# Sequence mixer of a decoder: decays from differences of running sums instead of spread logarithms

## What was changed

The logarithms of the 16 heads are copied side by side into a tile `cum` of 128 columns: each twice, as a high and a low part, and all of it again with the sign turned (`decay_logs`). One fp32r product with `upto` makes the running sums of all columns (`running`). ScalarE takes the high part of the sums, VectorE the low part (`low_cum`), and ScalarE makes two forms of the result, one with ones in half of the rows for the stationary side, and one for the moving side (`shape_cum`). VectorE spreads the second over four heads in 64 partitions (`spread_cum`). `decay` is then one product per group, 512 columns wide, whose contraction (67 or 128 rows) holds the high and low parts of both sums. Three further rows, made once (`hide_before`, `hide_columns`), put a large negative number on blocks that lie on the wrong side of the diagonal; `weigh_pair` clips what is left at 1 and masks it. `dt` is made without its low part, and C has one buffer instead of two.

```diff
-        bc = ph.ring("bc", 2, [P, 2 * DS])
+        bs, cs = ph.ring("bs", 2, [P, DS]), ph.one("cs", [P, DS])
         sq = ph.ring("sq", 2, [P, 4])
-        dt = ph.ring("dt", 2, [P, 4, NH])
-        dth = ph.ring("dth", 2, [P, NH], F32R)
+        dt = ph.ring("dt", 2, [P, 3, NH])
+        cum = ph.one("cum", [P, P], F32R)
+        cum_s = ph.ring("cum_s", 2, [P, P], F32R)
...
-        da_hi, da_lo = (ph.ring(n, 4, [P, HG // 2, P], F32R) for n in ("da_hi", "da_lo"))
+        cum_h = ph.ring("cum_h", NG, [P, HG, P], F32R)
...
@@ -207,6 +214,20 @@
 
         def group_of(i):
             return min(i, 1) if i < TPB else i // TPB + 1
+        far_rows, head_rows = (slice(P // 2, P // 2 + 3), slice(0, 3)), (slice(0, P // 2), slice(P // 2, P))
+        def decay_rows(q):
+            return slice(0, P if q // 2 else P // 2 + 3)
+        def by_half(ap):
+            return ap.rearrange("p (g v k s h) -> p s g v k h", g=2, v=2, k=2, s=2)
...
-                w.wait_ge("dt_step", 6 * m + 6)
-                da = dt[m % 2][:, 2, :]
-                e.matmul(bank[:, 0:NH], upto[:], da, start=True, stop=True)
-                e.matmul(bank[:, NH:2 * NH], beyond[:], da, start=True, stop=True)
-                e.matmul(bank[:, 2 * NH:3 * NH], ones[:], da, start=True, stop=True).then_inc(sig("sums_done"), 1)
+                w.wait_ge("mixer_consts", 1)
+                w.wait_ge("dt_step", 7 * m + 4)
+                logs = dt[m % 2][:, 2, :]
+                e.matmul(bank[:, 0:NH], upto_r[:].bitcast(F32), logs, start=True, stop=True)
+                e.matmul(bank[:, NH:2 * NH], beyond[:], logs, start=True, stop=True)
+                e.matmul(bank[:, 2 * NH:3 * NH], ones[:].broadcast_to([P, P]), logs, start=True, stop=True).then_inc(
+                    sig("sums_done"), 1)
+            def running(i):
+                bank = banks.claim(w, ("cum", i), "cum_lo", i + 1)
+                w.wait_ge("mixer_consts", 1)
+                w.wait_ge("dt_step", 7 * i + 7)
+                e.matmul(bank[:, 0:P], cum[:], upto_r[:], start=True, stop=True).then_inc(sig("cum_done"), 1)
 
...
@@ -430,14 +462,12 @@
             def decay(m, q):
                 G = NG * m + q
                 bank = banks.claim(w, ("decay", G), "decay_exp", G + 1)
-                w.wait_ge("mixer_consts", 1)
-                w.wait_ge("da_hi", G + 1)
-                w.wait_ge("da_lo", G + 1)
-                for k in range(2):
-                    n = (2 * G + k) % 4
-                    made = product(bank[:, k * 2 * P:(k + 1) * 2 * P],
-                                   [(beyond_r[:], half[n][:].rearrange("p a b -> p (a b)")) for half in (da_hi, da_lo)])
-                made.then_inc(sig("decay_summed"), 1)
+                w.wait_ge("far_rows", 17)
+                w.wait_ge("cum_shaped", 2 * m + 2)
+                w.wait_ge("cum_spread", G + 1)
+                rows = decay_rows(q)
+                e.matmul(bank[:], cum_s[q // 2][rows, :], cum_h[q][rows].rearrange("p a b -> p (a b)"), start=True,
+                         stop=True).then_inc(sig("decay_summed"), 1)
 
             def off_product(m, n):
                 if m % TPB == 0:
...
@@ -521,6 +552,7 @@
                 if mix:
                     decay(m, 3)
                 if new:
+                    running(i)
                     project(i, 4)
                 if mix:
                     off_product(m, 1)
...
             def mask_pair(m):
-                w.wait_ge("consts", 6)
+                w.wait_ge("mixer_consts", 1)
                 w.wait_ge("pair_done", m + 1)
-                e.tensor_tensor(cb[:], banks.of["pair", m][:, 0:P], upto[:], ALU.mult).then_inc(sig("cb_ready"), 1)
-
-            def spread_hi(m, q):
-                G = NG * m + q
-                w.wait_ge("dt_step", 6 * m + 6)
-                if G >= 2:
-                    w.wait_ge("decay_summed", G - 1)
-                for k in range(2):
-                    h = q * HG + k * HG // 2
-                    made = e.tensor_tensor(
-                        da_hi[(2 * G + k) % 4][:], upto[:].unsqueeze(1).broadcast_to([P, HG // 2, P]),
-                        dth[m % 2][:, h:h + HG // 2].bitcast(F32).unsqueeze(2).broadcast_to([P, HG // 2, P]),
-                        ALU.mult)
-                made.then_inc(sig("da_hi"), 1)
+                e.tensor_tensor(cb[:], banks.of["pair", m][:, 0:P], upto_r[:].bitcast(F32), ALU.mult).then_inc(sig("cb_ready"), 1)
+            def low_cum(i):
+                w.wait_ge("cum_hi", i + 1)
+                for first in (P // 4, 3 * P // 4):
+                    rows = slice(first, first + P // 4)
+                    made = e.tensor_tensor(cum[rows, :], banks.of["cum", i][rows, 0:P], cum[rows, :].bitcast(F32),
+                                           ALU.subtract)
+                made.then_inc(sig("cum_lo"), 1)
+            def spread_cum(i, q):
+                rows, first = head_rows[q // 2], q % 2 * HG
+                w.wait_ge("cum_shaped", 2 * i + 2)
+                if i:
+                    w.wait_ge("decay_summed", NG * (i - 1) + q + 1)
+                e.tensor_tensor(cum_h[q][rows], cum[rows, :].bitcast(F32).unsqueeze(1).broadcast_to([P // 2, HG, P]),
+                                eye_h[rows, first:first + HG].unsqueeze(2).broadcast_to([P // 2, HG, P]),
+                                ALU.mult).then_inc(sig("cum_spread"), 1)
 
             def weigh_pair(m, q):
                 G = NG * m + q
                 w.wait_ge("decay_exp", G + 1)
                 w.wait_ge("cb_ready", m + 1)
...
@@ -951,6 +985,14 @@
             low_piece(0)
             scale_un(0)
             low_uT(0)
+            w.wait_ge("consts", 8)
+            e.tensor_copy(upto_r[:], upto[:]).then_inc(sig("mixer_consts"), 1)
+            e.tensor_reduce(eye_h[:], ident[:].rearrange("p (b h) -> p h b", h=NH // 2), AX.X, ALU.add)
+            e.tensor_reduce(band[:], ident[:].rearrange("p (b h) -> p b h", h=NH // 2), AX.X, ALU.add).then_inc(
+                sig("mixer_consts"), 1)
+            w.wait_ge("mixer_consts", 2)
+            e.tensor_reduce(signs[:], band[:].rearrange("p (b s) -> p s b", s=2), AX.X, ALU.add).then_inc(
+                sig("mixer_consts"), 1)
...
             scale_un(1)
             low_piece(4)
             low_uT(1)
-            w.wait_ge("consts", 8)
-            e.tensor_copy(beyond_r[:], beyond[:]).then_inc(sig("mixer_consts"), 1)
             w.wait_ge("small_loaded", 80)
             e.tensor_tensor(bcw[:], bw[:], cw[:], ALU.mult).then_inc(sig("mixer_consts"), 1)
             gate_z(0, 0)
-            spread_hi(0, 0)
-            spread_hi(0, 1)
             gate_z(0, 1)
+            low_cum(0)
             for i in range(1, NT + 2):
                 m, k = i - 1, i - 2
                 new, mix, old = i < NT, m < NT, 0 <= k
@@ -976,18 +1015,19 @@
                     normal(i + 1)
                 if mix:
                     turned_bc(m)
+                if i == 1:
...
                     scale_bc(i)
                 if mix:
                     mask_pair(m)
-                    spread_hi(m, 2)
                 if i + 1 < NT:
                     scale_un(i + 1)
                 if mix:
                     weigh_pair(m, 0)
                     weigh_pair(m, 1)
-                    spread_hi(m, 3)
                 if i == 1:
                     low_piece(5)
                 if old:
...
@@ -1003,6 +1043,8 @@
                     gate_z(i, 0)
                 if mix:
                     weigh_pair(m, 3)
+                if new:
+                    low_cum(i)
                 if old:
                     low_yT(k, 1)
                 if new:
@@ -1011,11 +1053,15 @@
                     low_piece(6)
                 if mix:
                     scale_off(m, 1)
+                if new:
+                    spread_cum(i, 0)
+                    spread_cum(i, 1)
+                if mix:
                     gate_y(m, 1)
                     decay_state(m)
                 if new:
-                    spread_hi(i, 0)
-                    spread_hi(i, 1)
+                    spread_cum(i, 2)
+                    spread_cum(i, 3)
                 if i + 3 < NT and (i + 3) % TPB == 0:
                     a_stats((i + 3) // TPB + 1)
                 if old:
...
@@ -1514,18 +1560,18 @@
             def square_bc(i):
                 bank = banks.of["proj0", i, 0]
                 w.wait_ge("projected", 5 * i + 1)
+                if i:
+                    w.wait_ge("bc_turned", i)
                 if i >= 2:
-                    w.wait_ge("bc_scaled", i - 1)
-                    w.wait_ge("bc_turned", i - 1)
                     w.wait_ge("state_done", 2 * state_count(i - 2))
                 for n in range(2):
-                    made = e.activation(bc[i % 2][:, n * DS:(n + 1) * DS], bank[:, n * DS:(n + 1) * DS], ACT.Square,
+                    made = e.activation(bc_half(i, n)[:], bank[:, n * DS:(n + 1) * DS], ACT.Square,
```

(135 more changed lines are left out.)

18 lines of the change are left out of this document (5 added, 13 removed).

## What the kernel has to compute

```python
def segsum(x):
    # entry [i,j] = sum x[j+1..i]; -inf above diag
    T = x.shape[-1]
    xx = jnp.broadcast_to(x[..., :, None], x.shape + (T,))
    xx = jnp.where(jnp.tril(jnp.ones((T, T), dtype=bool), -1), xx, 0.0)
    s = jnp.cumsum(xx, axis=-2)
    return jnp.where(jnp.tril(jnp.ones((T, T), dtype=bool), 0), s, -jnp.inf)

dA = jax.nn.softplus(dt + dt_bias) * -jnp.exp(A_log)
L = jnp.exp(segsum(A))
Y_diag = jnp.einsum('bclhn,bcshn,bhcls,bcshp->bclhp', C, B, L, x)
```

## The kernel as it stood

| what | value |
|---|---|
| median of three runs | 1166.65 us |
| the profiled execution's own time | 1164.48 us |
| its span in the profile | 1162.6 us |
| TensorE busy (PE) | 1053.4 us, 91% |
| VectorE busy (DVE) | 878.3 us, 76% |
| ScalarE busy (ACT) | 583.0 us, 50% |
| GpSimd busy (POOL) | 542.4 us, 47% |
| mean granted TensorE clock | 0.972 |

### Profiler output for the unedited kernel

The page is one execution under the profiler, slowest core; times in us unless marked ns, Lnnn a source line. Parts: engine busy times, 40 slices in busy tenths (PEclk is TensorE's granted clock), DMA queues, the critical chain, the costliest instruction groups (busy, mean ns, idle before and its releaser), DMA issues.

```text
span 1162.6 us, 15116 instructions
## 1 busy us (share of the span) xinstructions
PE 1053.4 (91%) x5006; PEld 762.8 (66%) x5006; DVE 878.3 (76%) x1644; ACT 583.0 (50%) x1137; POOL 542.4 (47%) x822
## 2 busy tenths in 40 slices
PE   5889999999999999869999779997779999999796
PEld 3768888888888888644555467765556566666342
DVE  5778867886788677725776558866779999999974
ACT  4633343334333433135555547663557877787662
POOL 4465536553655345524777313204644554545420
PEclk9899999999999999989999979998989999999899
DMA  8200000000000000153110025510001112112123
GB/s 301 81 1 1 1 1 2 1 1 1 1 1 1 1 1 1 37 189 135 75 37 1 1 109 190 172 56 0 1 6 22 39 27 46 33 33 46 31 53 87
DMA packets 48428, 52.94 MB, mean 46 GB/s; under 512 B 34528, under 2 KB 35552, under 8 KB 46048
## 3 DMA queue, kind: packets, MB, share of 16 engines
q1 hardware_dynamic: 48352, 51.99, 14.2%
HBM read 39.92 MB, written 4.19 MB: 38 GB/s over the span
## 4 chain that ended last, share of the span: by engine, by line
PE 49%; DVE 18%; POOL 15%; issue 11%; ACT 5%; DMA 1%; DVEq 0%; POOLq 0%; ACTq 0%
PE bank L382 39%; PE bank L458 3%; PE bank L390 3%; POOL pv L2233 2%; POOL wq L2149 1%; DVE at L1313 1%; PE bank L449 1%; DVE o L1343 1%; PE bank L469 1%; POOL wq L2153 1%; DVE da_hi L866 1%; POOL wq L2159 1%; DVE fm L1426 1%; DVE half_lo L1189 1%; POOL y L2030 1%
## 5 line engine op out<-in xcount | busy, mean ns | idle before, releaser
L382 PE MATMUL bank<-win_hi,a_uT_hi 128*128 128x512 f32 (+1 forms) x320 | 127.9, 400 | 7.3 <-DVE win_lo L820 4.3
L382 PE MATMUL bank<-win_lo,a_uT_hi 128*128 128x512 f32 (+1 forms) x320 | 121.9, 381 | 0.0
L382 PE MATMUL bank<-win_hi,a_uT_lo 128*128 128x512 f32 (+1 forms) x320 | 121.3, 379 | 0.0
L2009 POOL TENSOR_TENSOR da_lo<-upto,dt 128x256 fp32r<-128x256 f32 x128 | 104.3, 844 | 3.4 <-PE bank L382 3.3
L1557 ACT ACTIVATE ex<-bank 128x48 f32<-128x48 f32 x16 | 3.4, 211 | 164.0 <-PE bank L423 164.0
L866 DVE TENSOR_TENSOR da_hi<-upto,dth 128x256 fp32r<-128x256 f32 x128 | 79.4, 668 | 0.0
L382 PEld LDWEIGHTS bank<-win_hi,a_uT_hi 128*128 128x128 f32 x320 | 62.1, 194 | 21.4 <-issue 6.3
L2030 POOL TENSOR_TENSOR y<-y,off 128x512 f32<-128x512 f32 x24 | 33.7, 1405 | 81.9 <-DVE off L888 81.9
L382 PEld LDWEIGHTS bank<-win_lo,a_uT_hi 128*128 128x128 f32 x320 | 61.9, 193 | 12.4 <-issue 2.7
L382 PEld LDWEIGHTS bank<-win_hi,a_uT_lo 128*128 128x128 f32 x320 | 61.8, 193 | 11.3
L458 PEld LDWEIGHTS bank<-xs,wgt 128*128 128x128 f32 x512 | 61.6, 193 | 10.8 <-issue 6.7
(11 more groups left out here) (317 smaller groups left out, 3054.2 us busy)
## 6 DMA issues: line engine op xcount, KB each, us to landing
wchunk<-w_in SPq DMA_DIRECT2D x32, 256.0 KB, 4.9
stage<-f_in SPq DMA_DIRECT2D x4, 1408.0 KB, 6.0
x<-x_in SPq DMA_DIRECT2D x16, 256.0 KB, 6.4
land<-win_in SPq DMA_DIRECT2D x4, 1024.0 KB, 8.4
wq<-ctxT_in SPq DMA_DIRECT2D x4, 1024.0 KB, 8.4
ctx<-ctx_in SPq DMA_DIRECT2D x4, 1024.0 KB, 5.8
out<-x SPq DMA_DIRECT2D x16, 256.0 KB, 2.6
first_stage<-f_in SPq DMA_DIRECT2D x2, 1408.0 KB, 13.9
```

The costliest lines, as they stand in the source:

```text
L382: made = e.matmul(bank, a, b, start=start and n == 0, stop=stop and n == len(pairs) - 1)
L2009: made = e.tensor_tensor(da_lo[(2 * G + k) % 4][:], upto[:].unsqueeze(1).broadcast_to([P, HG // 2, P]), dt[m % 2][:, 3, h:h + HG // 2].uns ...
```

## Timing with the edit

Change in run time: -0.43%.

The kernel after took 1161.08 us (median of five runs, 1159.58 to 1162.42) against 1166.65 us before: ratio 0.9957, 95% interval 0.9941 to 0.9973. It is faster by 5.6 us, a sixth of the 33 us that were forecast, and the time lies far above the range of 1122 to 1148 us.

A forecast was written before the change was run, and what follows sets the result against it. TensorE was taken to bound the kernel where the change acts: 2.45 us a tile, 39 us over sixteen tiles, less 3 for the fill and 3 for new waits, gave 33 us saved and 1133 us, range 1122 to 1148.

The forecast's parts named there:

- The price of the products: TensorE, per tile: sixteen 256-column products removed (4.35 us), four of 512 (1.6) and one of 128 (0.3) added; net 2.45 us.
- What bounds the kernel: Steady mixer: TensorE bounds it, busy 118.6 of 120 us, so time spared there shortens the tile nearly in full.
- VectorE about even and out of the way: VectorE, per tile: loses 5.4 us of spreads, gets 4.3 us plus two subtractions; at 23 us stays below TensorE's 27.5.
- The fill: Start of the kernel: first tile's spreads stand behind turned B and C, constants precede work that matters; 3 us lost.
- new waits: Allowance for waits that the change adds: 3 us lost, beside the 3 us for the fill.
- The new chain is hidden: Sum, split, signs and spread lie behind TensorE's last projection, second half of y, output product and next first projection.
- The slower end: VectorE spreads late every tile, TensorE stands some 3 us before first decay: 48 us lost against 39, 1176 us; chance 0.04.

## Review

### Why the prediction was wrong

**The price of the products, the step that failed.** I removed sixteen products of 256 columns at their printed durations (4.35 us a tile) and added four of 512 columns at 398 ns and one of 128 at 290 ns: 2.45 us a tile, 39 us. Durations overlap. From start to start a 256-column product takes 0.12 us and a 512-column one 0.23 us, so 2.09 us went and 1.16 us came: 0.93 us a tile, 15 us. This is the main cause of the small gain: 24 of the 27 us that lie between the 33 us forecast and the 5.6 us measured. It was shown in both directions. With the eight low products left out of the kernel before, tiles that wait for nothing got 0.97 us shorter (0.12 each) and the kernel 8.4 us faster, where durations say 36; with the decay products issued twice in the kernel after, such tiles got 0.8 to 0.9 us longer and the kernel 8.4 us slower, where durations say 29. Both lengths stood beside each other in the start times of before.

**What bounds the kernel: half right.** I said that TensorE bounds the mixer and that what it is spared comes through nearly in full. It holds in two tiles of four. The other two are paced by VectorE: TensorE needs the normalised input for its transposes, and that input stands at the end of an 11 us stretch in which VectorE never rests. It was so in the kernel before as well (six waits of TensorE for it, 5.1 us). The busy row that I read, 118.6 of 120 us, holds two of these waits (0.71 and 0.67 us); I took the missing 1.4 us for nothing. (Four tiles take 116.4 us by their start times, 29.1 a tile, and not the 30 that I read from the 120.)

**VectorE about even and out of the way: wrong in place.** Its total did fall, from 93.1 to 86.6 us in 120, and a new spread took 989 ns where I had 1067. But the spreads of head groups 2 and 3 had stood in the middle of an iteration, and the change set all four at its end, in the stretch that TensorE waits for: a wait grew to 1.20 us where it had been 0.71, and behind it the granted clock was 0.54 for 3.7 us. Per four tiles 1.74 us were won instead of 3.7. With the spreads left out after the first tile the kernel took 1149.9 us. With two of them moved back into the next iteration it took 1160.2, because GpSimd's logarithms, and the addition to y behind them, then waited for the moved spread; with GpSimd's statistics also put behind that addition it took 1151.9 us, and no tile between the fill and the last two waited any more. That is 16 us under before by the ratio (0.9861, interval 0.9824 to 0.9898). In its trace the mixer ends 11.8 us ahead of before: 5.0 us lost up to tile 1, 14.6 won from tile 1 to 14, and 2.2 behind it. The 14.6 are 0.73 to 0.84 us in each of the 13 steps, the cheaper products, and 0.8 to 0.9 us more in each of the five steps in which the kernel before waits.

**The fill: right in kind.** I gave 3 us for it, and 3 more for new waits. At the product of B and C of tile 1 the kernel after is 3.5 us behind (75.37 against 71.83 us): TensorE stands 2.2 us for the first tile's chain of sum, split, signs and spread, and 3.1 us for the logarithms of tile 1, in front of a projection that needs neither. With this sum alone moved behind the projection the kernel took 1158.6 us (ratio 0.9940), which is not clear of the 0.9957 of after. One trace prices the fill only roughly: the two kernels with moved spreads stand 1.5 and 5.0 us behind before at the same product, and from 36 to 80 us their granted clock is 0.92 and 0.83.

At the end of the mixer the kernel after is 5.8 us ahead (499.6 against 505.4 us). The ledger, by start times: 3.5 us lost up to tile 1, 6.7 won from tile 1 to 14 (13 x 0.93 would be 12.1), 1.2 lost in tile 14, which waits longer for the turned (transposed) B and C (3.05 against 1.09 us), and 3.9 won from tile 15 to the last output. Of the 3.9, some 2.5 us lie ahead of the last output product, where before waits 2.07 us for the weighed decays and after 0.45; 1.5 us are that product itself, 7.2 against 5.7 us, because in before the granted clock behind that wait was 0.61 from 488.8 to 493.0 us, and in after it was 1.00. Of the 5.8 us the profiled executions (spans of 1162.6 and 1159.4 us) keep 3.2, as the later stages, which the change leaves alone, took 2.6 us longer; the medians keep 5.6.

**The new chain is hidden: right** past the fill. I had expected the sum, the split, the signs and the spread to lie behind TensorE's other work, and the steady tiles show no wait for the spread decays.

**The slower end** (3 us lost before the first decay of every tile) did not come about; that wait, 2.2 us, exists in the first tile alone.

### What to carry to other kernels

Price a product on TensorE by the distance of start times in a run of its kind, never by its printed duration; for fp32r products here that is a factor of 1.7 to 2.4. Before counting a saving per tile, measure the length of each tile from a mark that recurs: tiles that are longer than the sum of their steps are set by another engine, or ran at a lower granted clock, and here they gave back 0 to 0.3 us of the 0.93. When a change moves work within an engine's program, look at which stretch of it another engine waits for, and follow a removed wait to the one that takes its place.

### What the runs showed of the hardware

- A product over 67 contraction rows took as long as one over 128. It is printed with 500 against 403 ns, but this is its place: both that stand behind narrow products are followed after 0.32 us instead of 0.23, and so is a 256-column product of the kernel before in the same place (0.20 against 0.12). In the run that issues each decay product twice, a pair over 67 rows behind narrow products takes 0.55 us, which is 0.32 and 0.23, and a pair over 128 rows behind wide ones 0.46.
- The weights of the first wide product are not loaded ahead under a narrow one: in the kernel after, the load of 0.19 us starts 0.03 us before its product at 219.47, behind products of 16 columns, and 0.23 us before its product at 197.98, behind one of 512 columns.
- TensorE's granted clock fell to its lower level (0.5, 1.2 GHz) after some waits and not after others. In the kernel after, the wait for the normalised input printed with 1.20 us (1.35 us by the steps) was followed by 3.7 us at 0.54 in one sequence of four tiles (189.4 to 193.1 us) and by 1.00 in the next (from 304.1 us). What decides was not tested.
- The weighing on VectorE fell from 1067 to 826 ns in the mean, though it got the minimum as a second operation, when GpSimd lost its spreads of 104 us in all. The new spreads took 673 to 2382 ns for the same shape. The traces fit that the two engines hinder each other: in the kernel after, a weighing that starts at 258.72 us, inside an addition of GpSimd from 258.35 to 259.94, takes 1.77 us, and the one at 263.13, with GpSimd at rest, 0.68. It was not isolated by a run.
